# Wide attention of a fused decoder kernel: each batch's own keys and values stored on the side its token rows lie on

## The chip, the cores and the metric

The kernel runs on 8 cores of one Trainium2 chip, each core with its own share of the batch and no traffic between them. The metric is the device time of one execution in microseconds (us), that of the slowest core. Before the change the median of 3 runs is 240.87 us (240.23 to 241.08). A difference of under about 0.5% (1.2 us) is not told from none here.

## The reference, cut to what matters

The reference is two decoder layers, each with attention, a second attention over a context, and a feed-forward part; every one of the six is followed by a residual addition and a layer normalisation. The change concerns the second one of layer 0 alone (`_L0_xattn_ref`). Its keys and values are the context rows and the projections of the token rows themselves, 64 of each for a batch:

```python
q = jnp.einsum('bsd,ed->bse', x, wq)
k_new = jnp.einsum('bsd,ed->bse', x, wk)
v_new = jnp.einsum('bsd,ed->bse', x, wv)
k = jnp.concatenate([k_cache, k_new], axis=1)      # k_cache = v_cache = ctx_2048
v = jnp.concatenate([v_cache, v_new], axis=1)
attn = jax.nn.softmax(jnp.einsum('bqd,bkd->bqk', q, k) * scale, axis=-1)
out = jnp.einsum('bqk,bkd->bqd', attn, v)
return jnp.einsum('bqd,ed->bqe', out, wo)
```

The softmax and the weighted sum run over all 128 keys of a batch, so the order of the keys does not matter as long as keys and values have the same one. x is 64 batches of 64 tokens of width 256; all of this is in float32.

## The kernel before, in words

Each core has 8 batches, that is 4 tiles (NT) of 128 token rows, two batches to a tile. Width 256 is two chunks (KC) of 128. Seven phases work on each tile: ALIBI, WIDE (the one changed, `wide_attention`), FFN, FOURIER, CROSS, ROUTING and EXPERTS. There is no planner at run time: a table `DUE` gives every part of every phase and tile a due time, and each engine issues its parts in the order of these times. So the order on each engine is fixed, several tiles and phases are in flight at once, and engines meet through semaphores alone. A wait holds everything that is queued behind it on its engine.

For one tile of WIDE the parts are:

- SP loads the context (line 997: keys, two transfers; line 999: values, one transfer). All three raise the semaphore `s.ctx[u]`, to 48.
- TensorE (PE) turns the rows (line 1017), ScalarE (ACT) copies them to `xt` (1099), PE projects queries and keys (1028), ACT copies the queries (1091), VectorE (DVE) copies the keys into `kk` (1119).
- PE projects the values (1040). Per batch it loads the 64 token columns as the stationary operand and streams 256 columns of `wv`, twice for the two chunks. Both batches write to PSUM partitions 64 to 127, side by side in 512 columns, since the projected keys stand behind the 64 context keys in the order of keys. ACT copies them into `vv` in one instruction of 64 partitions by 512 (1094).
- PE computes the scores (1049), DVE the row maximum (1105, 1107), ACT the exponential (1085), PE turns it (1059), ACT copies it (1080), PE weighs the values (1065), DVE copies (1114), PE projects (1071), DVE adds and takes the statistics (1125, 276 to 280), GpSimd (POOL) normalises (292 to 302).

Each float32 matmul of the program shows as two records in the profile, so the four matmuls of line 1040 are eight records and the two of line 1071 are four.

Other work runs between these parts. What matters below: the expert weights come in 32 slices. SP loads a slice (592) into one of four buffers once POOL has finished the slice that lay there before (603), ACT makes two copies of it (597, 598) and POOL a third (603). ACT's queue therefore also waits for the landings of these loads. Of the other phases the steps below name POOL's normalisation of ALIBI's rows (302); FFN's turn of its rows (1229) and ACT's gelu (1275); FOURIER's output projection (1353); and ACT's copy of values in ALIBI and CROSS (846), which is done as two instructions of 64 partitions each, 0 to 63 and 64 to 127.

Of the kernel before, what the change touches and what calls it, by code (L numbers as in the profile page):

```python
# [16 lines left out]
CORES = 8  # L17
BATCH, SEQ, D = 64, 64, 256
P = 128
NT = BATCH * SEQ // P // CORES  # L20
KC = D // P
# [39 lines left out]
def past(count):  # L61

    return count > 0
# [204 lines left out]
def count(ph, u):  # L268

    return (ph // 2) * NT + u + 1  # L270
# [12 lines left out]
def wait_sum(k, eng, ph, u):  # L283

    if past(count(ph, u) - 2):
        eng.wait_ge(k.ln[ph % 2].x_ready, count(ph, u) - 2)
# [18 lines left out]
def wait_rows(k, eng, ph, t):  # L305

    eng.wait_ge(k.ln[(ph - 1) % 2].x_ready, count(ph - 1, t))
# [666 lines left out]
def wide_attention(k, ph):  # L974

    nc, io, sb, ps = k.nc, k.io, k.sb, k.ps
    s, ln = Named(), k.ln[ph % 2]
# [3 lines left out]
                                   "negated", "exped", "inverted", "turned", "pt_out", "weighed", "o_out", "y_done"))  # L981
    s.ctx = [k.sem(f"wa_ctx_{t}") for t in range(NT)]

    kk, vv = sb("wa_keys", [P, NT, KC, 2, 2, SEQ]), sb("wa_values", [P, NT, 2, D])
    xt, qt, ot = sb("wa_x_t", [P, KC, P]), sb("wa_q_t", [P, KC, P]), sb("wa_o_t", [P, KC, P])
    pr, ptt, st = sb("wa_probs", [P, P]), sb("wa_probs_t", [P, P]), sb("wa_stats", [P, 2, 4])


    XT, PT, O = ps[:, 7, P:P + D], ps[:, 4, D:D + P], ps[:, 4, D:2 * D]
    Q, K, V = ps[:, 5, 0:D], ps[:, 5, D:2 * D], ps[:, 6, :]  # L990
    S, Y = ps[:, 7, 0:P], ps[:, 4, 0:D]
    k.left[ph] = {4: (ln.sum, count(ph, NT - 1)), 5: (s.k_out, NT), 6: (s.v_out, NT), 7: (s.exped, NT)}
    W, SCALE = k.c0, D ** -0.5

    def sync(e, part, u):
        for c in range(KC):
            e.dma_start(kk[:, u, c, :, 0, :], io["ctx_t"][u, :, c].rearrange("p (b j) -> p b j", b=2)).then_inc(
                s.ctx[u], 16)
        e.dma_start(vv[0:SEQ, u], io["ctx"][u]).then_inc(s.ctx[u], 16)

    def gpsimd(e, part, u):
        if part == "rstd":
# [4 lines left out]
    def tensor(e, part, u):  # L1007
        if part == "x_turned":
            wait_rows(k, e, ph, u)
            if u == 0:  # L1010

                e.wait_ge(k.four_done, 4)
            if past(u):

                e.wait_ge(s.exped, u)
            for c in range(KC):
                m = e.transpose(XT[:, c * P:(c + 1) * P], k.x[:, u, c * P:(c + 1) * P], k.ident)
            m.then_inc(s.x_turned, 1)
        if part == "qk":
            e.wait_ge(s.xt_out, u + 1)  # L1020
            if u == 0:
                e.wait_ge(k.loaded["c0"], 16)
            if past(u):
                e.wait_ge(s.k_out, u)
            for dst, n in ((Q, "wq"), (K, "wk")):
                for c in range(KC):
                    for i in range(KC):
                        m = e.matmul(dst[:, c * P:(c + 1) * P], W[n][:, i, c * P:(c + 1) * P], xt[:, i, :],
                                     start=(i == 0), stop=(i == KC - 1))
            m.then_inc(s.qk, 1)  # L1030
        if part == "values":
            e.wait_ge(s.qk, u + 1)
            if u == 0:

                e.wait_ge(k.c1_done, 4)
            if past(u):
                e.wait_ge(s.v_out, u)
            for bt in range(2):
                for i in range(KC):
                    m = e.matmul(V[SEQ:P, bt * D:(bt + 1) * D], xt[:, i, 64 * bt:64 * bt + 64], W["wv"][:, i, :],  # L1040
                                 start=(i == 0), stop=(i == KC - 1))
            m.then_inc(s.v, 1)
        if part == "scores":
            e.wait_ge(s.q_out, u + 1)
            e.wait_ge(s.k_out, u + 1)
            e.wait_ge(s.ctx[u], 48)
            for bt in range(2):
                for c in range(KC):
                    m = e.matmul(S[64 * bt:64 * bt + 64, :], qt[:, c, 64 * bt:64 * bt + 64], kk[:, u, c, bt],
                                 start=(c == 0), stop=(c == KC - 1))  # L1050
            m.then_inc(s.scored, 1)
        if part == "probs":

            if u == 0:
                e.wait_ge(k.c1_done, 4)
            e.wait_ge(s.exped, u + 1)
            if past(u):
                e.wait_ge(ln.sum, count(ph, u - 1))
            e.transpose(PT, pr[:], k.ident).then_inc(s.turned, 1)
        if part == "weighed":  # L1060
            e.wait_ge(s.pt_out, u + 1)
            e.wait_ge(s.v_out, u + 1)
            for c in range(KC):
                for bt in range(2):
                    m = e.matmul(O[:, c * P + 64 * bt:c * P + 64 * bt + 64], vv[:, u, bt, c * P:(c + 1) * P],
                                 ptt[:, 64 * bt:64 * bt + 64], start=True, stop=True)
            m.then_inc(s.weighed, 1)
        if part == "projected":
            e.wait_ge(s.o_out, u + 1)
            for c in range(KC):  # L1070
                m = e.matmul(Y, ot[:, c, :], W["wo"][:, c, :], start=(c == 0), stop=(c == KC - 1))
            m.then_inc(s.y_done, 1)

    def scalar(e, part, u):
        p = u % 2
        if part == "probs":
            e.wait_ge(s.turned, u + 1)
            if past(u):
                e.wait_ge(s.weighed, u)
            nc.scalar.copy(ptt[:], PT).then_inc(s.pt_out, 1)  # L1080
        if part == "exp":
            e.wait_ge(s.negated, u + 1)
            if past(u):
                e.wait_ge(s.turned, u)
            nc.scalar.activation(pr[:], S, ACT.Exp, bias=st[:, p, 1:2], scale=SCALE,
                                 accum_out=st[:, p, 2:3]).then_inc(s.exped, 1)
        if part == "queries":
            e.wait_ge(s.qk, u + 1)
            if past(u):
                e.wait_ge(s.scored, u)  # L1090
            nc.scalar.copy(qt[:], Q.rearrange("p (c n) -> p c n", c=KC)).then_inc(s.q_out, 1)
        if part == "values":
            e.wait_ge(s.v, u + 1)
            nc.scalar.copy(vv[SEQ:P, u], V[SEQ:P, :].rearrange("p (b n) -> p b n", b=2)).then_inc(s.v_out, 1)
        if part == "x_turned":
            e.wait_ge(s.x_turned, u + 1)
            if past(u):
                e.wait_ge(s.v, u)
            nc.scalar.copy(xt[:], XT.rearrange("p (c n) -> p c n", c=KC)).then_inc(s.xt_out, 1)

    def vector(e, part, u):
        p = u % 2
        if part == "max":
            e.wait_ge(s.scored, u + 1)
            e.tensor_reduce(st[:, p, 0:1], S, X, ALU.max).then_inc(s.maxed, 1)
            e.wait_ge(s.maxed, u + 1)
            e.tensor_scalar(st[:, p, 1:2], st[:, p, 0:1], -SCALE, None, ALU.mult).then_inc(s.negated, 1)
        if part == "outputs":
            e.wait_ge(s.exped, u + 1)
            e.reciprocal(st[:, p, 3:4], st[:, p, 2:3]).then_inc(s.inverted, 1)  # L1110
            e.wait_ge(s.weighed, u + 1)
            if past(u):
                e.wait_ge(s.y_done, u)
            e.tensor_copy(ot[:], O.rearrange("p (c n) -> p c n", c=KC)).then_inc(s.o_out, 1)
        if part == "keys":

            e.wait_ge(s.q_out, u + 1)
            for c in range(KC):
                m = e.tensor_copy(kk[:, u, c, :, 1, :], K[:, c * P:(c + 1) * P].rearrange("p (b j) -> p b j", b=2))
            m.then_inc(s.k_out, 1)  # L1120
        if part == "sum":
            e.wait_ge(s.y_done, u + 1)
            e.wait_ge(s.inverted, u + 1)
            wait_sum(k, e, ph, u)
            e.scalar_tensor_tensor(out=ln.r[:, p, :], in0=Y, scalar=st[:, p, 3:4], in1=k.x[:, u, :],
                                   op0=ALU.mult, op1=ALU.add).then_inc(ln.sum, 1)
            norm_stats(k, e, ph, u)

    return {"sync": sync, "gpsimd": gpsimd, "vector": vector, "tensor": tensor, "scalar": scalar}


# [628 lines left out]
def layouts(a):  # L1760
# [13 lines left out]
    def tiles_t(x):  # L1774
        return x.reshape(CORES, NT, P, KC, P).transpose(0, 1, 4, 3, 2)
# [3 lines left out]
    c = constants()  # L1779
    x, ctx = a["x"].reshape(-1, D), a["ctx_2048"].reshape(-1, D)  # L1780
# [25 lines left out]
    out = {n: np.ascontiguousarray(v) for n, v in out.items()}  # L1806
    split = {
        "x": x.reshape(CORES, NT, P, D).transpose(0, 2, 1, 3), "x_t": tiles_t(x), "ctx_t": tiles_t(ctx),
        "ctx": ctx.reshape(CORES, NT, 2, SEQ, D).transpose(0, 1, 3, 2, 4),
        "mask": a["mask_BxSxS2_ff0"].reshape(CORES, NT, P, SEQ),  # L1810
    }
    return [{**out, **{n: np.ascontiguousarray(v[core]) for n, v in split.items()}} for core in range(CORES)]
# [14 lines left out]
```

## Time and profile before

| | us |
|---|---|
| median of 3 runs | 240.87 |
| lowest and highest run | 240.23, 241.08 |
| profiled execution, its own time | 242.24 |
| span of its slowest core (core 0) | 240.2 |
| spans of the other cores | 236.0 to 239.2 |
| PE busy on core 0 | 208.5 (87%) |
| DVE, ACT, POOL busy on core 0 | 171.4, 131.6, 104.9 |

The rows further down are from core 0, with times from the start of its span. A timeline row gives the start, how long the group took, engine, line, operation, what is written and read, the shape (for PE with the size of the stationary operand in front, as 128\*64), the number of instructions and, in brackets, the idle time of the engine before it with what ended it. Records of one group overlap in the pipeline, so the time to the next group's start is somewhat less than the group's duration.

### The profile page before, as it was taken

To read this page: it belongs to the slowest core of one execution; us is meant where nothing else is said; L and a number is where in the kernel's file an instruction comes from. 1 tells how busy PE (TensorE), PEld (TensorE's weight loads), DVE (VectorE), ACT (ScalarE), POOL (GpSimd) and SP (SyncE) were. 2 spreads that over 40 slices of the span, in tenths; PEclk is the share of its full clock that TensorE was granted. 3 is DMA by queue.
4 is the path that set the end of the run, shared out by engine and by line. 5 is a ranking of instruction groups with operands and counts; after the bars stand their busy time and mean duration, and the time that the engine had idled before them with its cause. 6 is when DMAs were issued, how large, how long until landed. Compare 5 with 4: busy or idle time off the path is not lost.

```text
span 240.2 us, 4961 instructions; the slowest of 8 cores (236.0 to 240.2 us)
## 1 busy us (share of the span) xinstructions
PE 208.5 (87%) x1739; PEld 157.8 (66%) x1739; DVE 171.4 (71%) x506; ACT 131.6 (55%) x305; POOL 104.9 (44%) x156
## 2 busy tenths in 40 slices
PE   6677999999998886778786967999999999999990
PEld 5556788978757544455555655767787777777680
DVE  2129789974679799977899877886876883774731
ACT  2024459889779977526578283765672332433410
POOL 2014442962935999645275447418361331300202
PEclk9999999999999999979999797999999999999998
DMA  6999955423421344110221000001000000000010
GB/s 141 302 336 320 344 191 111 131 65 84 136 68 38 80 144 119 43 35 7 61 68 38 0 3 0 3 0 34 5 3 0 0 3 22 3 1 0 3 44 23
DMA packets 10584, 18.07 MB, mean 75 GB/s; under 512 B 3648, under 2 KB 9408, under 8 KB 10048
## 3 DMA queue, kind: packets, MB, share of 16 engines
q1 hardware_dynamic: 10560, 17.76, 25.0%
q8 instruction: 14, 0.23, 0.4%
q14 instruction: 10, 0.08, 0.1%
HBM read 17.23 MB, written 0.52 MB: 74 GB/s over the span
## 4 chain that ended last, share of the span: by engine, by line
PE 39%; DVE 7%; issue 2%; ACT 2%; POOL 1%; POOLq 0%; DVEq 0%; ACTq 0%
PE ps L1523 17%; PE ps L1550 9%; PE ps L1535 3%; PE ps L775 2%; PE ps L693 2%; PE ps L1353 1%; DVE h_k_masked L893 1%; PE ps L747 1%; ACT h_k_masked L826 1%; DVE h_scores L865 1%; PE ps L758 1%; PE ps L710 1%; PE ps L791 0%; ACT h_q_t L830 0%; DVE fa_norms L1380 0%
## 5 line engine op out<-in xcount | busy, mean ns | idle before, releaser
L1523 PE MATMUL ps<-w_hi,shared 128*128 128x352 f16 x192 | 41.8, 313 | 0.4 <-DVE shared L1585 0.4
L603 POOL TENSOR_TENSOR w_lo<-w_staged,w_hi 128x400 f16<-128x400 f32 x32 | 30.5, 961 | 5.4 <-ACT w_staged L598 5.4
L1559 ACT ACTIVATE ex_silu<-ps 128x176 f32<-128x176 f32 x48 | 15.0, 318 | 29.1 <-PE ps L1523 28.8
L952 POOL TENSOR_TENSOR h_scores<-h_scores,h_row_max 128x512 f32<-128x512 f32 x16 | 17.0, 1070 | 27.5 <-DVE h_row_max L868 27.5
L1585 DVE SCALAR_TENSOR_TENSOR shared<-ex_silu,ex_coefs,ps 128x176 f32<-128x176 f32 x48 | 18.7, 395 | 13.5 <-ACT ex_silu L1559 13.3
L1550 PE MATMUL ps<-w_hi,shared 128*128 128x256 f16 (+1 forms) x136 | 25.3, 273 | 0.0
L1523 PEld LDWEIGHTS ps<-w_hi,shared 128*128 128x128 f16 x192 | 18.0, 98 | 8.7 <-issue 1.5
L1523 PE MATMUL ps<-w_lo,shared 128*128 128x352 f16 x96 | 22.2, 312 | 0.0
L292 POOL TENSOR_SCALAR ln_odd_rstd<-ln_odd_mv 128x1 f32<-128x1 f32 x12 | 2.6, 221 | 37.8 <-DVE ln_odd_mv L278 37.7
L1550 PE MATMUL ps<-w_lo,shared 128*128 128x256 f16 (+1 forms) x68 | 18.5, 272 | 0.0
L1597 DVE TENSOR_TENSOR shared<-ps,shared 128x512 f16<-128x512 f32 (+1 forms) x20 | 12.1, 607 | 7.9 <-ACT shared L1574 7.8
L597 ACT ACTIVATE w_hi<-w_staged 128x400 f16<-128x400 f32 x32 | 17.2, 538 | 0.0
L598 ACT ACTIVATE w_staged<-w_staged 128x400 f32<-128x400 f32 x32 | 17.1, 534 | 0.0
L1574 ACT CAST shared<-ps 128x512 f16<-128x512 f32 (+1 forms) x20 | 10.4, 518 | 10.5 <-PE ps L1535 9.4
L1550 PEld LDWEIGHTS ps<-w_hi,shared 128*128 128x128 f16 (+1 forms) x136 | 13.3, 98 | 2.7 <-issue 0.8
L1467 POOL TENSOR_TENSOR ex_router<-euler,ex_router 128x9 f32<-128x9 f32 x4 | 7.2, 1808 | 14.0 <-DVE ex_router L1608 14.0
L1523 PEld LDWEIGHTS ps<-w_lo,shared 128*128 128x128 f16 x96 | 9.4, 98 | 4.9
L693 PE MATMUL ps<-h_k_masked,h_q_t 64*64 64x256 f32 x128 | 9.4, 413 | 3.6 <-ACT h_q_t L830 3.6
L838 ACT COPY h_probs_t<-ps 128x512 f32<-128x512 f32 x16 | 9.1, 590 | 5.5 <-PE ps L747 5.4
L292 POOL TENSOR_SCALAR ln_even_rstd<-ln_even_mv 128x1 f32<-128x1 f32 x12 | 2.7, 225 | 20.3 <-DVE ln_even_mv L278 20.1
L830 ACT ACTIVATE h_q_t<-ps,a_bq_scaled 128x128 f32<-128x128 f32 x8 | 2.5, 364 | 16.3 <-DVE h_k_masked L893 16.2
L868 DVE TENSOR_REDUCE h_row_max<-h_scores 128x8 f32<-128x512 f32 x16 | 11.0, 686 | 0.6
(221 smaller groups left out, 538.5 us busy)
## 6 DMA issues: line engine op xcount, KB each, us to landing
w_staged<-in_experts SPq DMA_DIRECT2D x32, 200.0 KB, 2.5
shared<-in_ffn SPq DMA_DIRECT2D x1, 2048.0 KB, 26.1
shared<-in_four SPq DMA_DIRECT2D x1, 1920.0 KB, 13.9
w_late<-in_late SPq DMA_DIRECT2D x1, 1487.0 KB, 18.2
w_c<-in_c SPq DMA_DIRECT2D x1, 1024.0 KB, 20.8
early<-in_a_qk SPq DMA_DIRECT2D x1, 512.0 KB, 5.5
h_x_t<-in_x_t SPq DMA_DIRECT2D x4, 128.0 KB, 12.0
early<-in_a_vo SPq DMA_DIRECT2D x1, 512.0 KB, 7.4
```

What stands on the lines that cost most here:

```text
L597: nc.scalar.activation(k.w_hi[:, i * EC:(i + 1) * EC], staged, ACT.Copy, scale=W_SCALE).then_inc(s_scaled, 1)
L598: nc.scalar.activation(staged, staged, ACT.Copy, scale=W_SCALE).then_inc(s_scaled, 1)
L603: e.tensor_tensor(k.w_lo[:, cols], we[:, i % STAGED, :], k.w_hi[:, cols], ALU.subtract).then_inc(k.w_lo_done, 1)
L693: m = e.matmul(S[64 * bt:64 * bt + 64, rg, c * D:(c + 1) * D], s.qt[rows, p, c, 64 * bt:64 * bt + 64], s.kt[rows, c, :, 64 * bt:64 * bt + ...
L868: e.tensor_reduce(s.mx[:, u % 2, heads], halves(u, half), X, ALU.max).then_inc(s.maxed, 1)
L952: e.tensor_tensor(halves(u, half), halves(u, half), largest, ALU.subtract).then_inc(s.shifted, 1)
L1523: m = e.matmul(GU[i % 2][:, 0:2 * FE], xt[:, u % 2, a, n, :], gu[c][:, n, unit, :], start=(a + c + n == 0), stop=(a == 1 and n == KC - 1))
L1550: m = e.matmul(Y, ht[0:rows, a, n, :], dn[c][0:rows, n, :], start=(n + a + c == 0), stop=(a == 1 and n == NH - 1))
L1559: nc.scalar.activation(act[:, i % 2], GU[i % 2][:, 0:FE], ACT.Silu, scale=LOGIT).then_inc(s.silu, 1)
L1574: nc.scalar.copy(ht[0:rows, 0, n0:n0 + nn, :], HT[0:rows, 0:nn * P].rearrange("p (n i) -> p n i", n=nn)).then_inc(s.ht_out, 1)
L1585: e.scalar_tensor_tensor(out=h[:, u % 2, unit * FE:(unit + 1) * FE], in0=act[:, i % 2], scalar=co[:, u % 2, min(unit, E8):min(unit, E8) + ...
L1597: e.tensor_tensor(ht[0:rows, 1, n0:n0 + nn, :], HT[0:rows, 0:nn * P].rearrange("p (n i) -> p n i", n=nn), ht[0:rows, 0, n0:n0 + nn, :], AL ...
```

## The change

The keys of a batch get another order. In `kk` the four blocks of 64 keys of a tile are now: own keys of batch 0, context of batch 0, context of batch 1, own keys of batch 1. In `vv` the own values of batch 0 lie on partitions 0 to 63 and those of batch 1 on 64 to 127, where the token rows themselves lie, and the context values lie on the other half. With that, one projection with all 128 token columns as the stationary operand puts every value on its partition: two matmuls take the place of four. The copy out of PSUM becomes two instructions of 64 partitions by 256. The context keys of a tile land in one piece of 128 elements in place of two of 64; the context values are loaded by two transfers in place of one, and the semaphore is awaited at 64. The host's layout of `ctx` changes to match. The due times are the same.

```diff
-    kk, vv = sb("wa_keys", [P, NT, KC, 2, 2, SEQ]), sb("wa_values", [P, NT, 2, D])
+    kk, vv = sb("wa_keys", [P, NT, KC, 4, SEQ]), sb("wa_values", [P, NT, 2, D])
...
-    Q, K, V = ps[:, 5, 0:D], ps[:, 5, D:2 * D], ps[:, 6, :]
+    Q, K, V = ps[:, 5, 0:D], ps[:, 5, D:2 * D], ps[:, 6, 0:D]
...
-            e.dma_start(kk[:, u, c, :, 0, :], io["ctx_t"][u, :, c].rearrange("p (b j) -> p b j", b=2)).then_inc(
+            e.dma_start(kk[:, u, c, 1:3, :], io["ctx_t"][u, :, c].rearrange("p (b j) -> p b j", b=2)).then_inc(
                 s.ctx[u], 16)
-        e.dma_start(vv[0:SEQ, u], io["ctx"][u]).then_inc(s.ctx[u], 16)
+        for bt in range(2):
+            e.dma_start(vv[SEQ * (1 - bt):SEQ * (2 - bt), u, bt], io["ctx"][u, bt]).then_inc(s.ctx[u], 16)
...
-            for bt in range(2):
-                for i in range(KC):
-                    m = e.matmul(V[SEQ:P, bt * D:(bt + 1) * D], xt[:, i, 64 * bt:64 * bt + 64], W["wv"][:, i, :],
-                                 start=(i == 0), stop=(i == KC - 1))
+            for i in range(KC):
+                m = e.matmul(V, xt[:, i, :], W["wv"][:, i, :], start=(i == 0), stop=(i == KC - 1))
...
-            e.wait_ge(s.ctx[u], 48)
+            e.wait_ge(s.ctx[u], 64)
...
-                    m = e.matmul(S[64 * bt:64 * bt + 64, :], qt[:, c, 64 * bt:64 * bt + 64], kk[:, u, c, bt],
+                    m = e.matmul(S[64 * bt:64 * bt + 64, :], qt[:, c, 64 * bt:64 * bt + 64], kk[:, u, c, 2 * bt:2 * bt + 2],
...
-            nc.scalar.copy(vv[SEQ:P, u], V[SEQ:P, :].rearrange("p (b n) -> p b n", b=2)).then_inc(s.v_out, 1)
+            for bt in range(2):
+                rows = slice(SEQ * bt, SEQ * (bt + 1))
+                m = nc.scalar.copy(vv[rows, u, bt], V[rows])
+            m.then_inc(s.v_out, 1)
...
-                m = e.tensor_copy(kk[:, u, c, :, 1, :], K[:, c * P:(c + 1) * P].rearrange("p (b j) -> p b j", b=2))
+                m = e.tensor_copy(kk[:, u, c, 0:4:3, :], K[:, c * P:(c + 1) * P].rearrange("p (b j) -> p b j", b=2))
...
-        "ctx": ctx.reshape(CORES, NT, 2, SEQ, D).transpose(0, 1, 3, 2, 4),
+        "ctx": ctx.reshape(CORES, NT, 2, SEQ, D),
```

## Rows read from the trace of the kernel before

**Rows 1.** Busy time by stretch; columns PE, PEld, DVE, ACT, POOL, clock, DMA share, GB/s.
```profile
57.70:77.00 19.30, 19.04 (x148) 14.00 (x148) 14.64 (x50) 16.04 (x36) 12.17 (x20) 1.00 0.27 76
...
73.00:80.00 7.00, 5.55 (x41) 4.18 (x41) 6.15 (x19) 6.60 (x13) 4.57 (x7) 1.00 0.12 33
...
80.50:102.00 21.50, 16.88 (x93) 10.35 (x91) 20.12 (x60) 15.62 (x31) 17.97 (x27) 1.00 0.39 108
...
102.00:106.00 4.00, 3.64 (x10) 2.73 (x10) 3.62 (x13) 0.16 (x1) 1.13 (x2) 0.57 0.19 51
...
156.00:235.00 79.00, 78.18 (x652) 58.83 (x650) 52.30 (x170) 34.53 (x89) 21.46 (x29) 1.00 0.03 9
```

**Rows 2.** The chain that ended last, where it enters the long stretch of PE.
```profile
156.56 1.95 PE ps L1523 x12
```

**Rows 3.** Timeline of PE, tile 1 of WIDE around the values.
```profile
59.26 1.13 PE L1071 MATMUL ps<-w_c,wa_o_t 128*128 128x256 f32 x4
60.32 1.94 PE L1040 MATMUL ps<-w_c,wa_x_t 128*64 128x256 f32 x8
62.19 0.44 PE L1017 MATMUL ps<-w_a_small,x_res 128*128 128x128 f32 x2
...
64.98 1.00 PE L1065 MATMUL ps<-wa_probs_t,wa_values 128*128 128x64 f32 x8
```

**Rows 4.** Timeline of PE, tile 0 of WIDE: values, then scores.
```profile
48.83 1.94 PE L1040 MATMUL ps<-w_c,wa_x_t 128*64 128x256 f32 x8
50.92 0.66 PE L1049 MATMUL ps<-wa_keys,wa_q_t 128*64 128x128 f32 x8 [0.15 <-issue]
```

**Rows 5.** Timeline of DVE, the copy of tile 0's keys.
```profile
50.34 0.48 DVE L1119 COPY wa_keys<-ps 128x128 f32<-128x128 f32 x2
```

**Rows 6.** Timeline of ACT, tile 1's values and turned weights, and what precedes them.
```profile
62.66 0.37 ACT L1099 COPY wa_x_t<-ps 128x256 f32<-128x256 f32 x1 [1.59 <-PE ps L1017]
62.93 0.54 ACT L597 ACTIVATE w_hi<-w_staged 128x400 f16<-128x400 f32 x1
...
64.53 0.27 ACT L1080 COPY wa_probs_t<-ps 128x128 f32<-128x128 f32 x1
```

**Rows 7.** SP's load of that slice of expert weights, and its time to landing.
```profile
60.18 0.34 SPq L592 DMA_DIRECT2D w_staged<-in_experts  x1
...
DMA to landing us min/median/max: 2.4/2.4/2.4
```

**Rows 8.** Timeline of PE, FFN's first turn after tile 2's values, and tile 3's rows.
```profile
68.70 0.44 PE L1229 MATMUL ps<-w_a_small,shared 128*128 128x128 f32 x2
...
71.62 0.41 PE L1017 MATMUL ps<-w_a_small,x_res 128*128 128x128 f32 x2
```

**Rows 9.** Timelines of POOL and ACT: tile 3's rows from ALIBI; the first gelu.
```profile
70.11 0.55 POOL L302 TENSOR_SCALAR x_res<-ln_even_sum,ln_even_minus_mean,ln_even_rstd 128x256 f32<-128x256 f32 x1 [0.18 <-POOL ln_even_rstd L294]
...
73.75 1.06 ACT L1275 ACTIVATE h_scores<-h_scores 128x1024 f32<-128x1024 f32 x1
```

**Rows 10.** Timeline of ACT: copies of 64 partitions, with the group ahead of each.
```profile
47.66 0.62 ACT L554 ACTIVATE c_woq<-ps 128x512 bf16<-128x512 f32 x1
48.13 0.75 ACT L846 COPY v_pairs<-ps 64x256 f32<-64x256 f32 x2
...
54.61 0.64 ACT L811 ACTIVATE h_o_t<-ps,w_a_small 128x128 f32<-128x128 f32 x2
55.27 0.58 ACT L1094 COPY wa_values<-ps 64x512 f32<-64x512 f32 x1
```

**Rows 11.** SP's loads of context values; ACT's wait after an early slice.
```profile
L999 SPq DMA_DIRECT2D wa_values<-in_ctx x4: 477/481/536, 39.1 to 55.0; - x4
...
44.75 0.37 ACT L1099 COPY wa_x_t<-ps 128x256 f32<-128x256 f32 x1 [0.57 <-PE ps L1017]
```

**Rows 12.** Timeline of PE: one group at the lower and at the full clock.
```profile
102.17 2.90 PE L1353 MATMUL ps<-f_out,early 128*128 128x256 f32 x6 [1.25 <-POOL early L1305]
...
114.72 1.46 PE L1353 MATMUL ps<-f_out,early 128*128 128x256 f32 x6
```

## The prediction

> **What bounds the kernel now.** I read the page's busy times first (the table above has them): PE is busy longer than any other engine. That is an average over stages, so I split the span. From 156 to 235 us PE is busy for 78.18 of 79 us, and the chain that ended last enters that stretch at 156.56 on PE's expert projections [rows 1, 2]. Whatever brings the start of this stretch forward by a microsecond ends the kernel a microsecond sooner; nothing inside it is changed. So the question is how much of a gain made in WIDE, between 48 and 84 us, is still there at 156. From 57.7 to 77 us PE is the limit too, busy for 19.04 of 19.3; from 80.5 to 102 it is DVE, busy for 20.12 of 21.5 with PE at 16.88 [rows 1]. A PE saving made after 80 is lost there; one made before 80 passes through if it brings DVE's inputs forward. Line 1040 has four groups of values matmuls, at about 49, 60, 67 and 80 us, which have to be looked at one by one.
>
> **What a values group saves on PE.** Now it is eight records at 128\*64 and lasts 1.94 us, 1.87 from its start to the next group's. Afterwards it is four records at 128\*128 with 256 columns, which is the form of the output projection in front of it: 1.13 us, 1.06 start to start [rows 3]. The difference of these two rows, 0.8, is the lower bound. The upper: four records in half the time of eight are 0.94, so both groups back to back would take 1.87 in place of the 2.93 between 59.26 and 62.19 [rows 3], which saves 1.06. I take 0.9, nearer to the row of the same form.
>
> The 1.06 of the projection in front is longer than 0.94, by a gap at the point where the form changes from 128\*128 to 128\*64 [rows 3]. The Trainium skill, "TensorEngine Tiling (Array Packing)", section "Key Properties", says that a change of tiling mode drains the engine; by that rule tiles 1 and 2, whose values stand between groups of the full form, would save 1.06 on PE, by the bare rows 0.8.
>
> **Tile 0: nothing.** After the values PE runs the scores, which wait for DVE's copy of the keys. That copy ends at 50.34 + 0.48 = 50.82 and the scores start at 50.92 [rows 4, 5]. Values that end 0.9 sooner leave PE idle until the same 50.92: a hole of about 1.0 where there is 0.15 now. DVE gets nothing sooner, since its copy does not wait for the values.
>
> **Tile 1: 0.4.** PE's next group moves from 62.19 to about 61.3, and ACT's copy of the rows, which had waited 1.59 for it, moves along to 61.8. Behind that copy ACT handles an expert slice [rows 6]. That slice's load was issued at 60.18 and takes 2.4 to land, so 62.6 [rows 7]; the issue waits on POOL, which the values don't move. ACT starts on the slice at 62.93 now, hence gains 0.3 and no more. Behind it in ACT's queue come the copies of values and turned weights; the latter ends at 64.53 + 0.27 = 64.80, and PE weighs the values at 64.98, 0.18 later, of which some 0.05 is needed for the hand-over [rows 3, 6]. PE's gain there is 0.3 + 0.1 = 0.4, the rest of the 0.9 turning into a wait of PE for ACT. Bounds: 0.1 if the load lands at 62.9, and the 1.06 if it lands before ACT is ready.
>
> **Tile 2: 0.9.** PE is busy without a gap from there on, so its second 0.9 adds up, to 1.3 at FFN's turn, 68.70 [rows 8]. Next to be late would be the turn of tile 3's rows, 71.62, whose rows come from POOL at 70.11 + 0.55 = 70.66 [rows 8, 9]. POOL follows tile 1's chain and comes forward by 0.4, to 70.26, so this turn can come forward by 1.3 and no more: it fits exactly. ACT's copy of these rows stands ahead of the first gelu (73.75) [rows 9], which opens FFN for DVE. So DVE's stage from 80 on starts 1.3 sooner. Bounds: 0.5 if ACT or DVE holds the scores of tile 2 back, 1.06.
>
> **Tile 3: nothing.** Its values run when DVE is already the limit [rows 1]; what PE gains becomes idle time ahead of DVE's copies. Bounds: 0 and 0.3.
>
> **What is added.** ACT copies two times 64x256 in place of once 64x512. The same pair in ALIBI takes 0.75 against 0.58, so 0.17 at most per tile. But a copy of partitions 0 to 63 starts before the group ahead has ended (48.13 against 47.66 + 0.62 = 48.28), while the present copy starts only after it (55.27 against 54.61 + 0.64 = 55.25) [rows 10]. That gives back 0.15, so where ACT is busy, tiles 0 and 1, the cost is about 0.02; where the copy waits for PE it is 0.17, at tile 2, in front of FFN's copy, which has 0.5 to spare. I count nothing; without that cover it is 4 x 0.17 = 0.7. One more SP issue per tile, 0.48 each [rows 11], stands ahead of a slice load about 40 us; that slice may land 0.2 to 0.5 late, and ACT after it has 0.57 of idle time [rows 11]. The context of tile 0 is asked for from about 39 us on and used at 50.92, that of the last tile at 55 and used near 80 [rows 4, 11], so 0.48 more is hidden. DVE's copy of the keys writes as many elements in as many pieces, and PE reads its keys as contiguously as before. Nothing for all of these; if the slice came over 0.57 late, up to 0.5.
>
> **The sum.** 0 + 0.4 + 0.9 + 0 = 1.3 us. Against the profiled execution: its own time is 242.24, of which 240.2 is the span and 2.0 lies around it; a span of 238.9 would give 240.94. The median of the runs shown is 1.37 under that execution, so I take the saving off the median: 240.87 - 1.3 = **239.6**.
>
> **The rivals.** *All of PE's saving arrives.* If the slice lands early, tile 1 gives 1.06 and tile 2 as much, 2.1 in all, and with tile 3's bound 2.4: 238.5 to 238.8. Against it speaks that the load is issued at 60.18 whatever the values do [rows 7]. *Hidden.* DVE, ACT or a load takes the place of PE in tile 2 as well, or the full form is no faster than the half one; then tile 1's 0.1 and tile 2's 0.5 are the most that arrives, 240.3 to 240.9, most likely 240.6. For it speaks that DVE is the limit after 80 and ACT is busy through WIDE; against it, that PE has next to no idle time from 57.7 to 77 and the projection's row shows the full form at 1.13 [rows 1, 3]. *Slower, by the clock.* PE's granted clock is 0.57 on average from 102 to 106, the lower level of 1.2 GHz for most of it, after PE had waited 1.25 and before that in several short waits [rows 1, 12]. A group then takes 2.90 against 1.46 [rows 12], and 43% of 4 us, 1.7 us, is lost. The change makes holes on PE: 1.0 ahead of tile 0's scores, 0.5 in tile 1, so this could come where PE sets the pace. It decides from the point where 1.7 exceeds what arrives: with 1.3 it ends at 241.3, with nothing at 242.6. Against it: from 73 to 80 us PE is busy for only 5.55 of 7 and keeps the full clock [rows 1]. The Trainium skill, "TensorE: Matmul & The Clock Gate", section "Part 1: The HAM clock gate", says that the gated clock is the default and that activity releases it; by that rule less work for PE can only bring drops nearer. The trace agrees that a drop follows waits.
>
> **How the numbers follow.** The forecast has 0.44, all of PE's saving 0.16, hidden 0.31, slower by the clock 0.09. The forecast's own bounds are 0.8 to 1.7 us (239.2 to 240.1). The range that leaves out at most 2 in 10 reaches from 238.6 to 241.0: it takes in most of the second case and all of the third, and leaves out the clock case. About 0.5%, 1.2 us, is what a measurement of this kernel can tell from no change, and my forecast lies close to that line: two thirds of it (0.28) and the second case make 0.44 for faster; the rest of the forecast, the hidden case and the mildest of the clock case 0.49; slower 0.07.
>
> **What would show it.** In the profile afterwards: values groups of four records near 1.05 us; a hole of about 1 us on PE ahead of tile 0's scores, which start at the same time after DVE's keys; ACT waiting for the landing of the slice after tile 1's rows; the first gelu about 1.3 sooner, near 72.4; DVE as full as now from 79 to 101; PE's long stretch starting near 155.3. I am wrong if the gelu moves by less than 0.5 or by over 2, if the pair of copies costs ACT its 0.17 each time, or if the clock drops between 50 and 80.

## The result, and the profile after

The changed kernel takes 239.53 us (median of 20 runs, 238.13 to 241.65) where the kernel before, run beside it, took 242.54 (239.48 to 245.6). The ratio is 0.9923, 95% interval 0.9897 to 0.995. Executions of a slower kind, like those of the kernel before up to 245.6, are left out of the ratios and of the mean spans below, so the ratio is nearer to 1 than the quotient of the two medians, 0.988. Two more sets of the unchanged text of the changed kernel, on two other occasions, gave 0.9919 and 0.9902 (E0 and E9 below). The gain is small, but it is there: 0.8 to 1.0%, about 1.9 to 2.4 us. The profiled execution took 239.99 us, 238.1 of it the span of its slowest core, core 5.

The rows below are from core 5. There tile 0's scores start at 51.78; on core 0 before they start at 50.92 [rows 4]. So 0.86 is taken off before a time is set beside one of the rows of before. To be free of that, the tables further down count from the start of tile 0's scores on each core and give the median of the 8 cores; up to FFN's norms in FOURIER most kernels agree on it within 0.1 us from core to core (E0 to E3 and E5 spread by 0.2 to 0.5, and three cores with a fall of the clock near 78 us come to the norms 0.6 to 0.8 late).

Timeline of PE in the changed kernel, tile 0 of WIDE (answers [rows 4]):

```profile
49.59 1.03 PE L1040 MATMUL ps<-w_c,wa_x_t 128*128 128x256 f32 x4
51.78 0.66 PE L1048 MATMUL ps<-wa_keys,wa_q_t 128*64 128x128 f32 x8 [1.16 <-issue]
```

The values are four records of 1.03 in place of eight of 1.94. In front of the scores there is now a hole of 1.16 where there was 0.15: what the values gave up is idle time. (The bracket's "issue" means that the view shows nothing that ended the hole.) The reason is in DVE's timeline of the same stretch (answers [rows 5]); its copy of the keys ends at 51.68, and 0.10 later the scores start, as before:

```profile
51.20 0.48 DVE L1121 COPY wa_keys<-ps 128x128 f32<-128x128 f32 x2
```

Timeline of PE, tile 1 (answers [rows 3]):

```profile
60.13 1.13 PE L1070 MATMUL ps<-w_c,wa_o_t 128*128 128x256 f32 x4
61.09 1.03 PE L1040 MATMUL ps<-w_c,wa_x_t 128*128 128x256 f32 x4
62.09 0.41 PE L1018 MATMUL ps<-w_a_small,x_res 128*128 128x128 f32 x2
...
65.43 1.10 PE L1064 MATMUL ps<-wa_probs_t,wa_values 128*128 128x64 f32 x8 [0.42 <-ACT wa_probs_t L1079]
```

Projection and values together now take 62.09 - 60.13 = 1.96 where they took 2.93: PE saves 0.97. Four records fewer are 0.86 of it, and the gaps around the half form (0.24, see E2) come to it; 0.13 is lost again, as the next record starts 348 ns after the group's last one and not 216. But the weighing starts only 0.41 sooner (65.43 - 0.86 = 64.57 against 64.98), since PE now waits 0.42 for ACT's copy of the turned weights. ACT's timeline of the same stretch (answers [rows 6]) says why ACT is late:

```profile
62.53 0.37 ACT L1101 COPY wa_x_t<-ps 128x256 f32<-128x256 f32 x1 [0.59 <-PE ps L1018]
63.49 0.54 ACT L597 ACTIVATE w_hi<-w_staged 128x400 f16<-128x400 f32 x1 [0.59 <-DMA w_staged<-in_experts]
63.94 0.52 ACT L598 ACTIVATE w_staged<-w_staged 128x400 f32<-128x400 f32 x1
64.36 0.73 ACT L1095 COPY wa_values<-ps 64x256 f32<-64x256 f32 x2
65.11 0.27 ACT L1079 COPY wa_probs_t<-ps 128x128 f32<-128x128 f32 x1
```

ACT has the rows done at 62.90 and then stands 0.59 for the landing of the expert slice. SP's timeline shows that the load itself has not moved: 61.04 - 0.86 = 60.18, as before [rows 7].

```profile
61.04 1.78 SPq L592 DMA_DIRECT2D w_staged<-in_experts  x2
```

PE's 1.0 us turned into ACT's wait for a load that the values do not move, all but 0.4 of it. The 0.4 holds for the start of the weighing. Behind its wait the group takes 1.10 in place of 1.00 [rows 3], so DVE's copy of the result, which waits for it, comes only 66.02 - (66.58 - 0.86) = 0.30 sooner. DVE's timeline before (core 0) and after:

```profile
66.02 0.42 DVE L1114 COPY wa_o_t<-ps 128x256 f32<-128x256 f32 x1 [2.21 <-PE ps L1065]
```

```profile
66.58 0.42 DVE L1116 COPY wa_o_t<-ps 128x256 f32<-128x256 f32 x1 [1.89 <-PE ps L1064]
```

From there DVE works without a gap to tile 2's keys and to ALIBI's sum, whose rows POOL normalises for tile 3.

Timelines of POOL, PE and ACT at tile 3's rows and the first gelu (answer [rows 8, 9]):

```profile
70.69 0.55 POOL L302 TENSOR_SCALAR x_res<-ln_even_sum,ln_even_minus_mean,ln_even_rstd 128x256 f32<-128x256 f32 x1 [0.18 <-POOL ln_even_rstd L294]
71.29 0.44 PE L1018 MATMUL ps<-w_a_small,x_res 128*128 128x128 f32 x2
...
71.77 0.37 ACT L1101 COPY wa_x_t<-ps 128x256 f32<-128x256 f32 x1
72.16 1.28 ACT L1277 ACT_TABLE_LOAD   x1
73.45 1.06 ACT L1277 ACTIVATE h_scores<-h_scores 128x1024 f32<-128x1024 f32 x1
```

POOL ends tile 3's rows at 71.24, which is 70.66 - (71.24 - 0.86) = 0.28 sooner than before [rows 9], and PE turns them 0.05 later, where before it came 0.96 after POOL. So POOL is now what this turn waits for. From there to the gelu everything follows at once. The gelu is 1.16 sooner on this core, 1.09 in the median of all cores.

Busy time by stretch (answers [rows 1], shifted): WIDE, the stretch in which DVE is the limit, and the experts:

```profile
58.56:77.86 19.30, 17.89 (x143) 13.96 (x144) 15.75 (x53) 17.43 (x41) 13.15 (x22) 1.00 0.28 76
...
80.20:101.70 21.50, 16.34 (x89) 10.11 (x89) 20.12 (x60) 15.64 (x32) 17.97 (x27) 1.00 0.41 107
155.50:232.70 77.20, 77.20 (x646) 58.31 (x644) 50.58 (x165) 33.48 (x86) 21.45 (x29) 1.00 0.03 9
```

In WIDE PE is down from 19.04 to 17.89 of 19.3, with the clock still at its full level; from 80 on DVE has its 20.12 as before; the experts' stretch is PE's alone, as before.

### The profile page after: what moved, and what is told of

Its sections match the earlier page's. It is cut to its first block, busy times and chain, and to the rows that moved or that the text cites. A ratio compares the mean times of both kernels' runs of the same rounds, so it can differ in the third digit from the quotient of the medians.

```text
span 238.1 us, 4937 instructions; the slowest of 8 cores (234.7 to 238.1 us)
## 1 busy us (share of the span) xinstructions
PE 203.8 (86%) x1723; PEld 155.4 (65%) x1723; DVE 171.3 (72%) x506; ACT 131.8 (55%) x309; POOL 104.9 (44%) x156
## 4 chain that ended last, share of the span: by engine, by line
PE 39%; DVE 7%; issue 2%; ACT 2%; POOL 1%; POOLq 0%; DVEq 0%; ACTq 0%
PE ps L1525 18%; PE ps L1552 10%; PE ps L1537 3%; PE ps L693 2%; PE ps L775 2%; PE ps L1355 1%; DVE h_k_masked L893 1%; PE ps L747 1%; ACT h_k_masked L826 1%; DVE h_scores L865 1%; PE ps L758 1%; PE ps L710 1%; PE ps L791 0%; ACT h_q_t L830 0%; DVE fa_norms L1382 0%
## 5 line engine op out<-in xcount | busy, mean ns | idle before, releaser
L693 PE MATMUL ps<-h_k_masked,h_q_t 64*64 64x256 f32 x128 | 10.0, 432 | 3.6 <-ACT h_q_t L830 3.6
L734 PE MATMUL ps<-h_x_t,early 128*128 128x128 f32 x64 | 9.8, 316 | 2.5 <-DMA h_x_t<-in_x_t 2.5
L734 PEld LDWEIGHTS ps<-h_x_t,early 128*128 128x128 f32 x64 | 9.1, 226 | 3.7 <-issue 3.3
```

The source lines that it names most:

```text
L693: m = e.matmul(S[64 * bt:64 * bt + 64, rg, c * D:(c + 1) * D], s.qt[rows, p, c, 64 * bt:64 * bt + 64], s.kt[rows, c, :, 64 * bt:64 * bt + ...
L734: m = e.matmul(dst[:, c * P:(c + 1) * P], wt[:, i, c * P:(c + 1) * P], s.xt[:, u, i, :], start=(i == 0), stop=(i == KC - 1))
```

## The experiments

The theory: the gain is made in tiles 1 and 2 alone, and the waits that remain (keys in tile 0, the expert slice in tile 1) are what keeps the rest of PE's saving from arriving. The rivals: that the gain comes from tiles 0 and 3 too, that it comes from the loads and not from PE, and that the form of the matmuls does not matter.

All results in one table, in us. Weighing, gelu and norms are the starts of tile 1's weighing, the first gelu and FOURIER's first norms after tile 0's scores; tail is from the end of the last matmul to the end of the span (median of 8 cores); span is how far the mean span of all cores lies under that of the kernel before on the same chip; accounted is worked out in the section on the prediction.

| kernel | weighing | gelu | norms | tail | span | accounted | ratio (95%) |
|---|---|---|---|---|---|---|---|
| before | 14.06 | 22.80 | 40.11 | 5.68 | | | |
| changed, the first set | 13.69 | 21.71 | 39.00 | 5.32 | | 1.47 | 0.9923 (0.9897 to 0.995) |
| E0 as changed | 13.64 | 21.66 | 38.98 | 5.33 | 1.67 | 1.49 | 0.9919 (0.988 to 0.9958) |
| E1 twice, tiles 0, 3 | 13.65 | 21.68 | 38.98 | 5.33 | 1.93 | 1.49 | 0.992 (0.9883 to 0.9957) |
| E2 twice, tiles 1, 2 | 13.77 | 22.26 | 39.56 | 5.33 | 1.09 | 0.91 | 0.995 (0.9925 to 0.9975) |
| E3 halves | 13.59 | 21.61 | 38.90 | 5.33 | 1.99 | 1.57 | 0.9928 (0.9896 to 0.9961) |
| E4 slice later | 13.08 | 20.96 | 38.26 | 5.33 | 2.47 | 2.21 | 0.9863 (0.9811 to 0.9914) |
| E5 round later | 13.62 | 21.64 | 38.96 | 5.33 | 2.21 | 2.15 | 0.9881 (0.9833 to 0.9929) |
| E6 halves, twice | 14.13 | 22.92 | 40.23 | 5.33 | 0.22 | 0.24 | 0.9971 (0.9932 to 1.0011) |
| E7 before, split load | 14.06 | 22.80 | 40.10 | 5.33 | 0.36 | 0.37 | 0.9986 (0.9941 to 1.0032) |
| E8 both moves | 13.08 | 20.97 | 38.25 | 5.33 | 2.87 | 2.86 | 0.9889 (0.9838 to 0.994) |
| E9 as changed | 13.65 | 21.68 | 38.96 | 5.33 | 1.96 | 1.51 | 0.9902 (0.987 to 0.9935) |
| E10 before, both moves | 14.31 | 23.05 | 40.36 | 5.68 | 0.60 | 0.38 | 0.996 (0.9928 to 0.9991) |
| E11 both moves again | 13.08 | 20.96 | 38.25 | 5.33 | 2.68 | 2.86 | 0.9864 (0.9817 to 0.9911) |

**E0 and E9, the changed kernel as it is**, for the comparison on the chip of the others.

> The changed kernel once more, so that the others of this group have it beside them. My theory (tiles 1 and 2 carry the gain, tile 0 loses it to the copy of its keys, tile 3 to the full VectorE): counted from the start of tile 0's scores, the first gelu starts 1.1 us sooner than before, and this 1.1 stays up to TensorE's last matmul on cores with equally many stretches at the lower clock; time 0.5 to 1.0% under the kernel before. Rival (all four projections save their share): the shift grows to 2 us or more by the last tile.

> The changed kernel as it is, for the comparison on the same chip: a ratio to the kernel before of 0.990 to 0.995, with the first gelu 21.6 to 21.8 us after tile 0's scores start, and 5.3 us from the last matmul to the end.

Both agree with the first set: gelu at 21.66 and 21.68, 1.14 and 1.12 sooner than before. The gain is still there at the end of PE's work: core 5 before and core 7 of E0 both have the lower clock at 130.2 and 143.9 us and nowhere else behind WIDE, and the last matmul ends 182.12 and 180.94 after tile 0's scores, 1.18 sooner.

**E1, the values of tiles 0 and 3 projected twice.** The outputs are the same; PE does double work in the two tiles where the theory says that its saving is lost.

```diff
-            for i in range(KC):
-                m = e.matmul(V, xt[:, i, :], W["wv"][:, i, :], start=(i == 0), stop=(i == KC - 1))
+            for again in range(2 if u in (0, 3) else 1):
+                for i in range(KC):
+                    m = e.matmul(V, xt[:, i, :], W["wv"][:, i, :], start=(i == 0), stop=(i == KC - 1))
```

> The new projection is issued twice for tiles 0 and 3, which takes the saving of about 0.9 us on TensorE away for these two tiles. My theory: tile 0's scores still start right after the copy of their keys, and the first gelu and FOURIER's first norms come at the same time after tile 0's scores as in the changed kernel, within 0.1 us; time as the changed kernel, some 0.5 to 1.0% under before. Rival (each tile's saving counts): about 1 to 1.8 us slower than the changed kernel, as slow as before.

Nothing moves: gelu 21.68 against 21.66 in E0, norms 38.98 in both. Tiles 0 and 3 have no part in the gain.

**E2, the values of tiles 1 and 2 projected twice** (the same edit with `u in (1, 2)`).

> The new projection is issued twice for tiles 1 and 2 only. My theory: the whole gain goes; the first gelu starts at 22.7 to 22.9 us after tile 0's scores, as in the kernel before, and the time is within 0.4% of before, while the two tiles that keep the saving show it as idle time of TensorE. Rival (the gain comes from the lighter loads of the context or from tiles 0 and 3): the gelu stays 1.1 us sooner than before.

This takes back half of the gain, not all: gelu 22.26. The sign is the theory's, the size is not. PE's timeline of E2, tile 1, core 5, shows where the other half is:

```profile
59.14 1.13 PE L1071 MATMUL ps<-w_c,wa_o_t 128*128 128x256 f32 x4
60.11 1.89 PE L1041 MATMUL ps<-w_c,wa_x_t 128*128 128x256 f32 x8
61.83 0.38 PE L1018 MATMUL ps<-w_a_small,x_res 128*128 128x128 f32 x2
```

Here are eight records again, as many as before, but projection and values take 61.83 - 59.14 = 2.69 where before they took 2.93 [rows 3]. In both, the records inside the group start 216 ns apart; before, the steps into the group, behind its first record and out of it were longer (309, 267 and 310 ns), and here they are not. So 0.24 us per group is the price of going from 128\*128 to 128\*64 and back, apart from the number of records; two groups make 0.48 of the 0.54 by which the gelu is still early.

**E3, the halves kept, but on opposite sides.** Two projections of 64 token columns each, as before; only their results go to PSUM partitions 0 to 63 and 64 to 127 in place of 64 to 127 twice.

```diff
-            for i in range(KC):
-                m = e.matmul(V, xt[:, i, :], W["wv"][:, i, :], start=(i == 0), stop=(i == KC - 1))
+            for bt in range(2):
+                for i in range(KC):
+                    m = e.matmul(V[64 * bt:64 * bt + 64, :], xt[:, i, 64 * bt:64 * bt + 64], W["wv"][:, i, :],
+                                 start=(i == 0), stop=(i == KC - 1))
```

> The new order of keys, but the projection as before in four matmuls of 64 token columns; now each batch writes its own half of the partitions, where both wrote the upper half. Theory A (before, the four ran one after the other because they shared a half of the array; on different halves two run beside each other, as the scores do): the group's start to the next group's stays near 1.0 us and the time equals the changed kernel's within 0.3%. Theory B (64 columns at a time cost as much as 128 whatever half they are on): the group takes 1.87 us again, the first gelu is back at 22.8 us after tile 0's scores, and the time is as before.

PE's timeline of E3, tile 1, core 1:

```profile
57.72 1.13 PE L1072 MATMUL ps<-w_c,wa_o_t 128*128 128x256 f32 x4
58.78 1.09 PE L1041 MATMUL ps<-w_c,wa_x_t 128*64 128x256 f32 x8
59.80 0.44 PE L1018 MATMUL ps<-w_a_small,x_res 128*128 128x128 f32 x2
```

Eight records of the half form, and the group takes 1.09, about as long as the full form's four (1.03). The records start in pairs, 13 ns apart: the two halves of the array work side by side. Before, both batches used the same half and followed one another at 216 ns. The full form is thus not what makes the values fast; that each batch has its own half is. The gelu comes at 21.61, as early as with the change.

**E6, E3 with the values of tiles 1 and 2 projected twice.**

> The new order of keys with the projection in halves of 64 columns, each batch on its own half of the partitions, and issued twice for tiles 1 and 2: the length and the form of the kernel before for these two tiles. My theory (half of what remained with the full form issued twice came from the two changes of form around each group): the first gelu is back at 22.7 to 22.9 us after tile 0's scores, where the full form issued twice gave 22.3. Rival (something else in the change brings that half microsecond): it stays at 22.2 to 22.4.

PE's timeline of E6, tile 1, core 1:

```profile
59.34 1.13 PE L1073 MATMUL ps<-w_c,wa_o_t 128*128 128x256 f32 x4
60.41 2.00 PE L1042 MATMUL ps<-w_c,wa_x_t 128*64 128x256 f32 x16
62.34 0.44 PE L1018 MATMUL ps<-w_a_small,x_res 128*128 128x128 f32 x2
```

From 59.34 to 62.34 are 3.00 us, 0.07 more than before, and with as much in tile 2 the gelu comes at 22.92, 0.12 later than before. With the PE time of the old values in tiles 1 and 2 the whole gain in WIDE is gone, though loads and copies are those of the change. PE's time in these two tiles is the cause.

**E7, the kernel before with the context values loaded by two transfers**, which is the change's one addition on SP, alone.

```diff
-        e.dma_start(vv[0:SEQ, u], io["ctx"][u]).then_inc(s.ctx[u], 16)
+        for bt in range(2):
+            e.dma_start(vv[0:SEQ, u, bt], io["ctx"][u][:, bt]).then_inc(s.ctx[u], 16)
...
-            e.wait_ge(s.ctx[u], 48)
+            e.wait_ge(s.ctx[u], 64)
```

> The kernel before with one part of the change alone: the context values of a tile are loaded by two transfers in place of one, into the old places. My theory for the span: nothing moves between tile 0's scores and TensorE's last matmul; the first gelu stays at 22.8 us after tile 0's scores. For the 0.36 us by which the changed kernel's tail after the last matmul is shorter (5.31 against 5.67): theory A, it comes with the instruction stream of the queue that issues the loads, so the tail is 5.3 here too and the time 0.1 to 0.2% under before; theory B, it comes with TensorE's or ScalarE's stream, and the tail stays at 5.67.

In WIDE nothing moves (gelu 22.80), so the extra issue is hidden and the loads give nothing there. But the end of the program does. The chain that ended last, its last entry, on core 0: before, changed, and E7:

```profile
237.11 0.60 POOLq L1678
```

```profile
232.83 0.61 POOLq L1680
```

```profile
233.39 0.61 POOLq L1679
```

The spans of these cores end at 240.2, 235.6 and 236.1, so 3.1, 2.8 and 2.7 us after that entry. The output's last transfer lands in the same time in all three (1.7 us in the median); what differs comes after it, in SP's closing instructions: on these cores 0.45 us pass from the start of its last branch to that of its closing drain before, 0.16 in the changed kernel and in E7. From the last matmul on it is 5.68 before and 5.32 to 5.34 in every kernel with the split load, E7 among them, while E10, which has no split load, is at 5.68. So 0.36 us come with one more issue per tile in SP's stream. Why SP ends sooner with it, no run here shows.

**E4, ACT's slice after tile 1's rows due later**: 58.6 becomes 60.65, so that ACT makes tile 1's copies first and the slice behind them.

```diff
-        ("split", "high"): (... 54.9, 58.6, 61.9, ...
+        ("split", "high"): (... 54.9, 60.65, 61.9, ...
```

> The changed kernel with one due time moved: ScalarE makes its copies of the expert slice that is in flight during tile 1 only after tile 1's values, turned weights and ALIBI's copy, so that their copies don't queue behind its landing. My theory (the landing of that slice holds tile 1 back): TensorE weighs tile 1's values 13.0 to 13.2 us after tile 0's scores in place of 13.7, the first gelu comes at 21.0 to 21.3 in place of 21.7, and the time falls by another 0.4 to 0.7 us. Rival (tile 1 is held by something else, or FFN's order on VectorE takes over at once): the gelu stays within 0.15 us of the changed kernel.

ACT's timeline of E4 on core 1, then PE's:

```profile
61.40 0.37 ACT L1101 COPY wa_x_t<-ps 128x256 f32<-128x256 f32 x1 [0.59 <-PE ps L1018]
61.67 0.74 ACT L1095 COPY wa_values<-ps 64x256 f32<-64x256 f32 x2
62.44 0.27 ACT L1079 COPY wa_probs_t<-ps 128x128 f32<-128x128 f32 x1
```

```profile
61.83 2.05 PE L1029 MATMUL ps<-wa_x_t,w_c 128*128 128x128 f32 x16
63.72 1.00 PE L1064 MATMUL ps<-wa_probs_t,wa_values 128*128 128x64 f32 x8
```

ACT has the turned weights at 62.71, a microsecond before PE is through with its projection, and PE no longer waits. The weighing is 0.98 sooner than before, all of what PE saves, and the gelu 1.84. The cores agree on the weighing within 0.02 us, as they did before, where they lie up to 0.4 apart in the kernels in which ACT stands for the slice. The slice was the wait of tile 1.

**E5, DVE's round of weights ahead of tile 0's keys due later**: the third `ffn_round`, 44.6, becomes 49.5.

```diff
-        ("prepare", "ffn_round"): (43, 43.7, 44.6, 49.6),
+        ("prepare", "ffn_round"): (43, 43.7, 49.5, 49.6),
```

> The changed kernel with one due time moved: the third of four rounding steps of FFN's weights on VectorE runs after tile 0's maximum, not ahead of the ALIBI addition and the copy of tile 0's keys. My theory (tile 0's saving was lost because VectorE brings the keys late): the idle time of TensorE ahead of tile 0's scores falls from 1.2 us to under 0.4, the scores start 0.8 to 1.1 us sooner, and 0.3 to 0.7 us of it is left at the first gelu, the rest lost to the exponential of ALIBI's last tile; the time falls by 0.3 to 0.7 us against the changed kernel. Rival (the keys wait for the copy of the queries, not for the rounding): the idle time stays at 1 us or more.

DVE's timeline on core 1, of the changed kernel and then of E5:

```profile
44.33 3.55 DVE L490 TENSOR_SCALAR shared<-shared,wrq 128x1024 f32<-128x1024 f32 x3
47.80 0.41 DVE L910 TENSOR_TENSOR ln_even_sum<-ps,x_res 128x256 f32<-128x256 f32 x1
...
49.00 0.48 DVE L1121 COPY wa_keys<-ps 128x128 f32<-128x128 f32 x2
```

```profile
44.39 2.10 DVE L490 TENSOR_SCALAR shared<-shared,wrq 128x1024 f32<-128x1024 f32 x2
47.21 0.43 DVE L910 TENSOR_TENSOR ln_even_sum<-ps,x_res 128x256 f32<-128x256 f32 x1 [0.72 <-PE ps L758]
...
48.42 0.48 DVE L1121 COPY wa_keys<-ps 128x128 f32<-128x128 f32 x2
```

The keys come 0.58 sooner, and PE's hole ahead of tile 0's scores falls from 1.16 to 0.52, by 0.64. The rest stays because DVE's sum ahead of the keys now waits 0.72 for PE's projection in ALIBI. Counted from the scores the remainder of WIDE is as in the changed kernel, so the 0.64 is kept. That is less than the 0.8 to 1.1 expected at the scores, but nothing of it is lost on the way to the gelu, where 0.3 to 0.7 was expected to be left.

**E8 and E11, both moves together.**

> The changed kernel with both moves at once: ACT's slice after tile 1's rows due later (E4), and DVE's round of weights due after tile 0's keys (E5). By the theory the two waits stand in different stretches (ahead of tile 0's scores, and ahead of tile 1's weighing), so what each gave adds up: about 0.64 us for the one and 0.74 for the other. PE's idle time ahead of tile 0's scores then stays near 0.5 (1.16 in the changed kernel); counted from tile 0's scores tile 1's weighing starts at 13.0 to 13.1, the first gelu at 20.9 to 21.0, FFN's first norms at 38.2 to 38.3; the mean span of the cores lies 1.2 to 1.5 us under the changed kernel's, 234.4 to 234.7, and the time near 238.2. The rival: the moved work of DVE or ACT collides once both are moved (the keys of tile 1 or the slice come late), so that the gelu stays at 21.3 to 21.7 and the span gains no more than the better one of the two moves alone, 0.7.

> The kernel with the change and both moves, once more, on the chip on which the moves alone are run. A ratio to the kernel before of 0.984 to 0.990 and a mean span of the cores 2.6 to 3.2 us under that of the kernel before (2.87 the first time); PE's idle time ahead of tile 0's scores 0.5, the first gelu 20.97 us after these scores. If its span lies less than 2.2 us under, then what the two moves add does not stand beyond the lower clock's stretches, and no gain over the change alone can be claimed.

In WIDE the two add up as expected: the hole is 0.52, the gelu 20.97 after the scores, 0.64 + 0.71 = 1.35 sooner than with the change alone. The spans keep less than the 1.2 to 1.5 expected: 234.95 against 235.86 of E9 on the same chip, 0.91. The medians, 238.9 and 239.07, are the lowest here beside E4's 238.85, but the intervals of E4, E8 and E11 overlap that of the change. That a version with moves beats the change is shown in the trace of WIDE and in the mean spans, not beyond doubt in the time.

**E10, the kernel before with both moves.**

> The kernel before with the two due times of the experiment on both moves (DVE's round of weights after tile 0's keys, ACT's slice after tile 1's rows), and nothing of the change. By the theory these two waits are there only because the change takes PE's work away: in the kernel before PE stands at most 0.15 us ahead of tile 0's scores and, ahead of tile 1's weighing, its projection of the queries ends about as late as ACT's copies. So the moves alone give 0.1 to 0.3 us: PE's idle time ahead of tile 0's scores goes from 0.15 to nothing, and counted from these scores tile 1's weighing starts at 13.95 to 14.06 (14.06 before) and the first gelu at 22.65 to 22.8 (22.80). The rival: DVE's and ACT's queues held tile 0 and tile 1 back in the kernel before as well, so that the moves are worth the same 0.6 and 0.7 us without the change; then the weighing starts near 13.4 and the gelu near 22.1.

Counted from the scores, weighing and gelu come 0.25 later than before, where neither the theory nor the rival had them; but the scores themselves come 0.63 sooner after the start of the values: 0.38 in all, a little over the theory's 0.3 and far under the rival's 1.3. PE's and DVE's timelines on core 1 show that here PE is the limit again: the keys are ready at 48.41, the scores start 0.10 later as in the other kernels, but now among the last of the values, so that PE has no hole left to close:

```profile
47.05 1.73 PE L1040 MATMUL ps<-w_c,wa_x_t 128*64 128x256 f32 x7
48.51 0.29 PE L1049 MATMUL ps<-wa_keys,wa_q_t 128*64 128x128 f32 x1
48.61 0.38 PE L1040 MATMUL ps<-w_c,wa_x_t 128*64 128x256 f32 x1
```

The same two moves are worth 0.38 in WIDE without the change and 1.35 with it. They pay because the change had made PE wait.

## Why the prediction was right, and where it was not

- **What a values group saves: 0.9 of 0.8 to 1.06.** Measured 0.97 (2.93 to 1.96), between the bounds. The Trainium skill, "TensorEngine Tiling (Array Packing)", section "Key Properties", says that a change of tiling mode drains the engine; the trace agrees, with 0.24 us per group in E2 from the form alone; the 1.06 that the forecast had by that rule was not reached, as 0.13 went behind the group. The same section says that different tiles can execute in parallel; E3's pairs 13 ns apart agree.
- **Tile 0: nothing.** Right: the hole is 1.16 (about 1.0 forecast), and E1 shows that filling it costs nothing. E5 shows one thing that holds the keys, DVE's round of weights, and what is next behind it, PE's projection in ALIBI.
- **Tile 1: 0.4.** Right in place and size: 0.37 in the median of the cores. ACT waits for the landing, and E4 takes exactly that wait away.
- **Tile 2: 0.9.** Here the sum was mis-sized. PE's second saving did arrive at tile 2's scores (16.89 against 18.15, 1.26 in all), but the gelu gained only 1.09. The step that failed is that POOL "comes forward by 0.4" with tile 1, so that tile 3's rows would fit 1.3 exactly. POOL follows the end of tile 1's weighing by way of DVE, and that end came only 0.3 sooner: POOL came forward by 0.28 on core 5 (0.25 in the median). Its slack was the 0.96 that the prediction had, less 0.05 for the hand-over, and 0.28 + 0.96 - 0.05 = 1.19 is by how much PE could turn the rows sooner. So tile 2 gave 0.7, and the sum of WIDE is 1.1, not 1.3; E2, E6 and E4 move the gelu with PE's time and ACT's wait in these tiles. In E4 POOL ends 1.00 sooner, PE turns the rows 0.05 after it again, and the gelu follows by 1.84.
- **Tile 3: nothing.** Right, by E1 and by the norms, which gain 1.11, as much as the gelu's 1.09.
- **What is added costs nothing.** Right for the copies where ACT is busy (in tile 1, from the slice's second copy to the copy of the weights, 65.11 - 63.94 = 1.17 against 64.53 - 63.37 = 1.16 before) and for the issue in WIDE (E7). That the extra issue would *shorten* the end of the program by 0.36 was not in the sum and has no explanation here.
- **The sum against the time.** Forecast 1.3 off 240.87, 239.6; measured 239.53, but beside a kernel before that ran at 242.54, and the ratio says 1.9. The parts: 1.1 in WIDE and 0.36 at the end make 1.5 (the column "accounted": the gain at the norms, plus the 0.64 or 0.63 by which tile 0's scores come sooner in E5, E8, E10 and E11, plus 0.36 where the load is split). The mean spans differ from it by -0.18 to +0.45 over the twelve runs, 0.17 on average; for the changed kernel by 0.18 and 0.45. That the median agrees so well with the forecast is partly chance: a term too large in tile 2, a term overlooked at the end, and a base that lay lower than the later runs.
- **Slower by the clock.** It did not decide the time, but one of its signs showed on single cores. On core 5 from 48 to 80 us the granted clock stayed at its full level, with the hole of 1.16 in it. On core 7 of the same execution it fell at 79.2 (0.51 granted from 79.2 to 82.6), on one core of E0 at 77.5 and on one of E5 at 77.3; these are the cores that come to the norms 0.6 to 0.8 late. That is 3 of 88 cores with the change, against none of 24 in the kernel before, E7 and E10, too few to say that the holes bring it. After 94 us the clock has an effect in all kernels, and it blurs: each core has one to three short stretches at the lower of the two levels between 94 and 147 us. Comparing cores of the kernel before with and without one, it costs about 1.1 us at 96, 1.7 at 102, 1.3 at 130 and 0.9 at 144. One profile each shows 16 of them on the eight cores before, 14 in E7 and E10, 18 in E6, and 10 to 15 where WIDE ends half a microsecond sooner or more. What decides their number was not found: the mean clock over all runs does not follow it (0.974 to 0.975 before, 0.976 to 0.977 changed, 0.974 to 0.975 with both moves). Whether the clock is also why the span of E8 lies only 0.91 under that of E9 stays open: E8 and E11 are near their accounted gain (2.87 and 2.68 against 2.86), and it is E9 that lies 0.45 above its own.
- **The rivals.** *All of PE's saving arrives* came near only with E4, in which the slice is moved: 1.84 at the gelu, of 2.1. *Hidden* allowed 0.6 at most; the gelu gained 1.09, and E2 and E6 show that it is PE's time that gave it.

## What to carry to other kernels

A microsecond taken from the busiest engine arrives only where the other inputs of the next step are not already due; follow each copy of the edit to the wait that ends last behind it, and say which queue that wait stands in. Where the work of the busy engine shrinks, look at the fixed order of the other engines again: the same two moves gave 0.38 us in WIDE before the change and 1.35 after it. When two halves of a matmul are to be packed, see first whether they can use different halves of the array: here that gave the same gelu as the full form (E3). E3 has the new order of keys too, since it is this order that puts the two batches on different partitions.

## What the runs showed of the hardware that was not expected

- Matmuls of 64 columns on the same half of the array follow one another 216 ns apart; on opposite halves they start in pairs 13 ns apart (E3), and eight take 1.09 us where four full ones take 1.03.
- A group of another form between two of the full form costs 0.24 us (E2 against [rows 3]) beyond its records.
- One more DMA issue per tile in SP's stream ended the program 0.36 us sooner in every kernel that had it (5.32 to 5.34 us after the last matmul against 5.68), with the output's transfers taking the same time to land (1.7 us).
